# Loading the input image in two column halves from two DMA queues

### What does this kernel compute?

```python
def ln2d(x, g, b):
    mu = x.mean(axis=1, keepdims=True)
    var = x.var(axis=1, keepdims=True)
    return (x - mu) / jnp.sqrt(var + EPS_LN) * g[:, None, None] + b[:, None, None]
...
x = gelu(ln2d(conv1x1(inp, p1_w, p1_b), n1_g, n1_b))
x_cnn, attn_in = jnp.split(x, 2, axis=1)
x_cnn = gelu(dwconv3x3(x_cnn, dw_w, dw_b))
...
attn = attention_cc(attn_in, ch_ia, qkv_w, qkv_b, qdw_w, qdw_b, temp)
...
x = gelu(conv1x1(x, cat_w, cat_b))
y = x + inp
```

### What was edited?

The whole load of `x` on SyncE's queue becomes two loads of 288 columns each. The first stays at its place behind pack_a on SyncE's queue. The second is issued by ScalarE on its own queue as ScalarE's first instruction, before its table load, and counts on a semaphore of its own. TensorE waits for each half just before the matmul that reads it.

```diff
-        stored = sem("stored")
+        stored, x_last_loaded = sem("stored"), sem("x_last_loaded")
...
         def _(sp):
-            for n in ("pack_a", "pack_x", "pack_b", "pack_q", "pack_r", "pack_d", "pack_c"):
+            sp.dma_start(held["pack_a"][:], packs["pack_a"]).then_inc(loaded["pack_a"], 16)
+            sp.dma_start(half(x_in, 0), half(packs["pack_x"], 0)).then_inc(loaded["pack_x"], 16)
+            for n in ("pack_b", "pack_q", "pack_r", "pack_d", "pack_c"):
                 sp.dma_start(held[n][:], packs[n]).then_inc(loaded[n], 16)
...
             pe.wait_ge(prep_taken, 1)
-            pe.wait_ge(loaded["pack_x"], 16)
-            for c in range(2):
+            for c in range(2):
+                pe.wait_ge((loaded["pack_x"], x_last_loaded)[c], 16)
                 mm(bank(CEN_BANKS[c]), w_p1[:], half(x_in, c), start=False, stop=True).then_inc(cen_ready, 1)
...
+            act.dma_start(half(x_in, 1), half(packs["pack_x"], 1)).then_inc(x_last_loaded, 16)
             table(ROOT)
```

### Where does the old version spend its time?

The page is one execution under the profiler, slowest core; times in us unless marked ns, Lnnn a source line. Parts: engine busy times, 40 slices in busy tenths (PEclk is TensorE's granted clock), DMA queues, the critical chain, the costliest instruction groups (busy, mean ns, idle before and its releaser), DMA issues.

```text
span 76.0 us, 1773 instructions; the slowest of 8 cores (74.1 to 76.0 us)
## 1 busy us (share of the span) xinstructions
PE 66.4 (87%) x746; PEld 40.4 (53%) x746; DVE 37.2 (49%) x100; ACT 44.9 (59%) x77; POOL 6.8 (9%) x16
## 2 busy tenths in 40 slices
PE   4997999999698967998999999999898899979640
PEld 4864589555296734754667256434333332668410
DVE  4500045926559340450996200660998995655130
ACT  6000699048695396447783743644979897346940
POOL 7100940750000000000000000000000000000000
PEclk9999999999999999999999999999999999999999
DMA  0979989100000000000000000000000000000002
GB/s 10 100 221 290 318 269 327 62 0 0 0 0 0 13 0 0 0 0 0 0 0 4 0 9 0 0 9 0 0 0 0 0 0 9 0 0 0 9 0 78
DMA packets 1256, 3.28 MB, mean 43 GB/s; under 512 B 272, under 2 KB 528, under 8 KB 1248
## 3 DMA queue, kind: packets, MB, share of 16 engines
q1 hardware_dynamic: 1248, 3.16, 15.0%
HBM read 3.02 MB, written 0.15 MB: 42 GB/s over the span
## 4 chain that ended last, share of the span: by engine, by line
PE 63%; ACT 16%; DVE 7%; DMA 7%; issue 3%; ACTq 1%; SPq 0%; DVEq 0%
PE ps L488 7%; DMA pack_x_sb<-pack_x 7%; PE ps L341 5%; PE ps L479 5%; PE ps L579 4%; PE ps L297 4%; PE ps L518 3%; PE ps L442 3%; PE ps L301 3%; PE ps L503 3%; ACT dt L732 3%; PE ps L497 2%; PE ps L395 2%; PE ps L326 2%; PE ps L469 2%
## 5 line engine op out<-in xcount | busy, mean ns | idle before, releaser
L297 PE MATMUL ps<-idle 128*128 128x128 f32 x50 | 8.2, 311 | 1.0 <-DVE idle L792 1.0
L297 PEld LDWEIGHTS ps<-idle 128*128 128x128 f32 x50 | 7.5, 219 | 1.5 <-DVE idle L792 1.0
L488 PE MATMUL ps<-x_tok,pack_d_sb 64*64 64x288 f32 x96 | 7.0, 412 | 0.1
L341 PE MATMUL ps<-xa,pack_q_sb 128*32 128x288 f32 x48 | 6.4, 406 | 0.0
L341 PE MATMUL ps<-xb,pack_q_sb 128*32 128x288 f32 x48 | 6.4, 407 | 0.0
L950 DVE SCALAR_TENSOR_TENSOR yb<-xc,pack_c_sb,zs 128x576 f32<-128x576 f32 x4 | 3.2, 813 | 5.9 <-ACT xc L724 5.9
L488 PEld LDWEIGHTS ps<-x_tok,pack_d_sb 64*64 64x64 f32 x96 | 3.2, 132 | 3.5 <-issue 2.2
L724 ACT ACTIVATE xc<-ps,pack_c_sb 128x576 f32<-128x576 f32 x4 | 3.0, 742 | 3.3 <-PE ps L488 3.3
L301 PE MATMUL ps<-sq,mean 128*128 128x288 f32 x12 | 3.8, 427 | 0.8 <-ACT sq L700 0.6
L649 ACT ACTIVATE sq<-ps 128x288 f32<-128x288 f32 x2 | 0.8, 412 | 5.8 <-PE ps L317 5.8
L732 ACT ACTIVATE dt<-ps,pack_c_sb 128x576 f32<-128x576 f32 x4 | 2.7, 738 | 2.5 <-PE ps L503 2.5
(11 more groups left out here) (194 smaller groups left out, 139.2 us busy)
## 6 DMA issues: line engine op xcount, KB each, us to landing
pack_r_sb<-pack_r SPq DMA_DIRECT2D x1, 966.5 KB, 9.3
pack_d_sb<-pack_d SPq DMA_DIRECT2D x1, 544.0 KB, 10.6
pack_q_sb<-pack_q SPq DMA_DIRECT2D x1, 408.0 KB, 6.5
pack_c_sb<-pack_c SPq DMA_DIRECT2D x1, 373.5 KB, 11.1
pack_b_sb<-pack_b SPq DMA_DIRECT2D x1, 330.0 KB, 5.9
pack_x_sb<-pack_x SPq DMA_DIRECT2D x1, 288.0 KB, 5.2
out<-fin SPq DMA_DIRECT2D x2, 72.0 KB, 1.6
pack_a_sb<-pack_a SPq DMA_DIRECT2D x1, 34.5 KB, 1.8
```

The costliest lines, as they stand in the source:

```text
L297: mm(ps[:, b, 0:P], idle[:], idle[:], start=True, stop=True)
L341: last = mm(bank(CONV_BANK[g], HALF, slice(C * t, C * (t + 1))), weights[:, k, a], (xb if a else xa)[:, HH * c + k:HH * (c + 1) + k, 0:G], ...
L488: last = mm(bank(2 * SLOT[d] + kind, HALF, part_rows(h)), w_conv[rows, k, block], window(d, k)[rows], start=(begins and k == 0), stop=(k = ...
```

### How fast was the old version?

| | before |
|---|---|
| time, median of 3 (lowest to highest) | 77.47 us (77.42 to 78.05) |
| time of the profiled execution | 77.76 us |
| its span on the slowest core (core 5) | 76.0 us |
| spans of the 8 cores | 74.1 to 76.0 us |
| TensorE busy on core 5 | 66.4 us, 87% |
| ScalarE, VectorE busy on core 5 | 44.9 us, 37.2 us |
| transfer of pack_x in the chain that ended last | 7% of the span |
| pack_x, issue to landing, on core 5 | 5.2 us |

### What was expected?

It took the profiled core's TensorE as bound, only just, by x's arrival: -0.45 + 0.2 = -0.25 us from 77.47 gives about 77.2, stated as 77.3 us since another core may set the end; range 76.9 to 77.9.

### Faster or slower?

New time over old: 1.0096, so slower.

The kernel became slower: 78.08 us (median of 20 runs, 77.71 to 78.43) against 77.47 us (median of 20 runs), ratio 1.0096, 95% interval 1.0078 to 1.0113. Some executions run in a slower state of the chip; ratios here are of the others alone, so this one is not the quotient of the two medians. The profiled execution took 78.02 us, with 76.2 us of span on its slowest core (core 7); the eight spans go from 74.2 to 76.2 us.

The account below looks back on a forecast made before the run.

Parts of the forecast that it names:

- The wait of 0.45 us for x ends: Ahead of the first projection matmul on the profiled core: both halves land before TensorE is ready, gaining at most 0.45 us.
- no other core could gain: On the other cores: no gain, since on core 3 x took 2.9 us, not 5.2, and landed long before 6 us.
- The issue ahead of ScalarE's table load costs nothing: At ScalarE's start: one issue before the table load is free, as ScalarE then stands idle 5.81 us, until 7.81 us.
- pack_a lands 0.2 us later: At the first loads: pack_a shares the DMA engines with the early half of x and lands 0.2 us later.
- That delays the whole chain on every core: From pack_a's landing on: its lateness of 0.2 us passes to the whole chain on every core.
- Everything behind the projection merely shifts: Behind the projection: everything should only shift in time, since it starts from the same tiles.
- The other side, 78.0 us, with pack_a 0.57 us late on a core that x did not limit: Strongest opposing case: pack_a waits behind all of the early half, x limits nothing on the end-setting core; 77.47 + 0.57 = 78.0 us.

### Why was the prediction wrong?

The prediction was 77.3 us, in a range of 76.9 to 77.9; measured were 78.08 us. It put the price of the early load at 0.2 us, paid as a shift of the whole chain, and left out that TensorE's pace can change. The main cause, stated alone: a load of 144 KB issued on ScalarE's queue at the same time as pack_a made pack_a land up to 2.9 us after its issue instead of at most 2.4. On four cores TensorE ran out of warm-up work and stood still for about 0.5 us, and after that pause its matmuls kept the half pace for longer on three of them, the three slowest cores. With both halves issued on SyncE's queue pack_a is on time, and the kernel takes 77.19 us; a pause made there by two warm-up matmuls fewer raises that to 77.77 us. With the change as it is, one warm-up matmul more takes the pause away while pack_a stays late, and the time falls from 78.08 to 77.54 us.

- *The wait of 0.45 us for x ends.* Right that it ends, but under-sized: by the starts of the matmuls x had held the slowest core for 0.67 us. With both halves on one queue behind pack_a, the kernel took 77.19 us, ratio 0.9962 to the kernel before, so the split is worth about 0.3 us there. That no other core could gain was wrong: in the kernel before, core 7 had stood 0.69 us waiting for x.
- *The issue ahead of ScalarE's table load costs nothing.* Nothing speaks against it: the table load began at 1.15 us instead of 0.72, and ScalarE still stood idle for 5.32 us ahead of its first square on the slowest core.
- *pack_a lands 0.2 us later.* Mis-sized. The packets of the two loads did run among each other, but the last of pack_a's bytes came 0.5 us later (2.15 to 2.64 us, medians of the eight cores), and the longest landing over the cores went from 2.4 to 2.9 us. The four latest landings are on cores where the stretch from the last packet to the landing was long as well, 0.73 to 0.85 us.
- *That delays the whole chain on every core.* This failed too. Before, pack_a landed on the slowest core at 2.51 us, 0.53 us before the warm-up matmuls made room at 3.04; lateness up to there costs nothing, and the four cores where pack_a took 2.2 us after the change still began the preparation at 3.04 us. Past it, TensorE stands still. On the slowest cores of the two profiled runs pack_a landed 1.1 us later (2.51 and 3.61), and the preparation moved by 0.6 us, from 3.04 to 3.65. This eats what the vanished wait for x gave: the first x matmul starts at 6.47 and 6.48 us.
- *Everything behind the projection merely shifts.* This step failed where it was not looked for: ahead of the first convolution the pace itself changed. The x matmuls took 2.13 us instead of 1.72 and the averages of squares 1.46 instead of 1.21 on the slowest cores. Behind the first convolution it held: 62.4 and 62.5 us to the end.
- *The other side, 78.0 us, with pack_a 0.57 us late on a core that x did not limit.* Its time came close to what was measured by luck. Its lateness is near that of pack_a's bytes, but it passed all of it on to the chain, where the warm-up covers the first half microsecond, and it had no pause in it. A late pack_a without the pause gave 77.54 us.

The Trainium skill, "DMA: Bandwidth & Descriptors", section "Issuing engines are not separate DMA queues", says that loads started by different engines run on the same 16 DMA engines and interleave, so that a second issuer saves only issue time. The runs agree: an unused load on the second queue made pack_a take up to 3.0 us instead of at most 2.4. And the Trainium skill, "TensorE: Matmul & The Clock Gate", section "What's actually happening", says of TensorE's clock: "the default state is throttled, and activity releases the throttle". The durations agree with its two levels, 1.2 and 2.4 GHz, by the factor of 2.0 between the 2.29 us that four matmul records of 288 columns took on the slowest core and the 1.14 us of four such records on another core.

What stays open: why the stretch from pack_a's last packet to its landing is 0.3 us on some cores and 0.9 on others, with and without the change, and why one of the four cores that paused did not keep the half pace for longer. That the half pace is TensorE's clock is read from the durations; the granted clock of the records shows 1.00 in that stretch. And the extra warm-up matmul both closes the pause and adds work, as two fewer both open it and take work away; pause and amount of work were not separated.

### What carries over to other kernels?

A small transfer at the head of the chain does best with the DMA engines to itself: here 144 KB issued beside it from another queue brought its bytes 0.5 us later, and 144 KB issued from another queue after deep loads landed 5.7 to 10.4 us after its issue. When loads are split over two queues, look at the landing of the small one on the worst core, not at that of the large one, and compare it with the moment when the engine that waits for it runs out of other work. And a pause in TensorE's first microseconds can cost half a microsecond of pace behind it (0.54 and 0.58 us here), so give the warm-up enough matmuls to cover the latest landing.

### What did the runs show of the hardware?

- A table load does not hold back a DMA issue that stands behind it in ScalarE's program: the issue came 0.03 us after the table load of 1.28 us had begun.
- A load on a second queue was not served at once: 144 KB issued at 2.87 us, beside deep loads on the other queue, had its first data packet at 7.43 us and landed 9.8 us after its issue, while the same size took 2.4 to 3.1 us when issued at 0.72 us. The DMA engines were busy, if not over 90% throughout: on core 5 before their mean share was 0.86 from 2 to 4 us, 0.85 to 6, 1.06 to 8, 1.05 to 10 and 0.92 to 12.
- Even without a pause the pace rises at different times on different cores: in the kernel before, the four x records took between 1.14 and 1.92 us over the eight cores. Single records date the rise. Over the profiled executions of all kernels but the one whose second half landed 9.8 us after its issue, the first record that ran wholly at the full pace (about 0.27 us for 128 columns, 0.41 for 288) began between 4.4 and 8.0 us on the 36 cores without a pause of over 0.1 us ahead of the preparation, and between 5.8 and 9.6 us on the 20 cores with one, on seven of them after 8.0 us. So a pause does not always put the rise off, but only with a pause did it come after 8.0 us.
- At the start the granted clock of the records reads 1.00 and does not show this rise; it did show a later fall. When TensorE had stood still for several microseconds, waiting for the half that came 9.8 us after its issue, the granted clock of core 7 read 0.50, that is 1.2 GHz, and the two x records took 1.33 us, where the two before the stand had taken 0.68:

```profile
5.40 0.68 PE L319 MATMUL ps<-pack_x_sb,w_p 128*128 128x288 f32 x2
12.76 1.33 PE L319 MATMUL ps<-pack_x_sb,w_p 128*128 128x288 f32 x2 [6.68 <-DMA pack_x_sb<-pack_x]
```

These are the engines' busy times and the granted clock by stretch of that core (us, PE, PEld, DVE, ACT, POOL, PEclk, DMA share, GB/s):

```profile
6.00:8.00 2.00, 0.08 (x1) 0.00 (x0) 0.00 (x0) 0.41 (x1) 0.99 (x1) 1.00 0.99 288
8.00:10.00 2.00, 0.00 (x0) 0.00 (x0) 0.00 (x0) 0.00 (x0) 1.41 (x3) 0.59 1.03 305
10.00:12.00 2.00, 0.00 (x0) 0.00 (x0) 0.00 (x0) 0.00 (x0) 0.27 (x1) 0.50 0.93 293
```
